# Shared experts with their weights stationary and the tokens of two tiles moving

## The edit

The up matmuls of the shared experts have the unit's weights stationary (128 by 128 pieces) and the tokens of two tiles moving (256 columns), so the hidden tile comes out with the hidden columns on its partitions, and is not transposed. A unit on two tiles takes two slots: half of its up matmuls in each. Its silu, product and high and low halves are done once for 256 columns; its down matmuls for the first tile run in the slot after the second, those for the second tile in the slot behind that. The banks of PSUM are dealt anew (one for the experts' output rows), tokens for the shared experts are loaded in half chunks, the shared weights are split in halves, one a slot. The slots are all unrolled, and the raw expert weights have three buffers instead of four. Waits for the last shared work stand in the attention, and the last two down products between its first scores.

```diff
+CHUNK_SLOT = {2 * q + a: 2 * NS * q - 1 + a for q in range(PAIRS) for a in range(2)}
+
+
+def out_slot(v):
+
+    return 2 * NS * (v // 2 + 1) + 1 + v % 2
...
-            eraw = sb("eraw", [P, 4, WCOLS], phase=middle)
+            eraw = sb("eraw", [P, 3, WCOLS], phase=middle)
             sraw = [sb("sraw0", [P, WCOLS], phase=middle)]
-            xtile = sb("xtile", [P, DC, P], phase=middle)
+            xtile = sb("xtile", [P, 2, 2 * P], phase=middle)
+            sraw.append(sb("sraw1", [P, WCOLS], phase=middle))
             xg = sb("xg", [P, 4, XROW], phase=middle)
             ew_r = [sb("ew_r0", [P, 2, WCOLS], F32R, middle)]
-            xst_r = sb("xst_r", [P, 2, DC, P], F32R, middle)
-            xT_r = sb("xT_r", [P, 2, 2, DC, P], F32R, middle)
+            xst_r = sb("xst_r", [P, 2, DC, 2 * P], F32R, middle)
+            hT_r = sb("hT_r", [P, 2, 2 * P], F32R, middle)
+            hs = sb("hs", [P, 2 * P], phase=middle)
...
+            def load_chunk(c):
+                q, a = c // 2, c % 2
+                for b in range(2):
+                    sp.dma_start(xtile[:, b, :].rearrange("p (t n) -> p t n", n=P),
+                                 xT_dram[2 * q:2 * q + 2, :, 2 * a + b, :].rearrange("t p n -> p t n")).then_inc(xtile_in, 16)
...
+            def shared_high(u, half):
+                if half == 0:
+                    act.wait_ge(sw_in[u % 2], 16 * (u // 2 + 1))
+                    if u == 1:
+                        act.wait_ge(v_out, 16 * NCH)
+                        for b in range(NBITS):
+                            act.wait_ge(bits_out[b], bits_stored(b))
+                cols = PARTS[half]
+                act.activation(sw_r[u][:, 0, cols], sraw[u % 2][:, cols], ACT.Copy).then_inc(sw_high, 1)
...
+            def chunk_high(c):
+                q, a = c // 2, c % 2
+                act.wait_ge(xtile_in, 32 * (c + 1))
+                at_least(act, sx_ps, 2 * NS * q - 1 + a)
+                act.activation(xst_r[:, 0, 2 * a:2 * a + 2], xtile[:, :, :], ACT.Copy).then_inc(st_high, 1)
...
+            def shared_silu(k):
+                act.wait_ge(sx_ps, 2 * (k + 1))
+                at_least(act, hT_low[1], k)
+                act.activation(hs[:, :], psum[:, 2, 0:2 * P], ACT.Silu).then_inc(silu_ok[1], 1)
+
+            def hidden_high(s):
+                act.wait_ge(hT_ps, s + 1)
+                at_least(act, y_ps, s)
+                act.activation(h_r[:, 0], psum[:, 4, 0:P], ACT.Copy).then_inc(hT_high[0], 1)
+
+            def shared_hidden_high(k):
+                act.wait_ge(h_ok[1], k + 1)
+                at_least(act, sh_ps, 2 * k)
+                act.activation(hT_r[:, 0], hs[:, :], ACT.Copy).then_inc(hT_high[1], 1)
...
-            def step(base, f, i):
-                s = base + f
-                expert = not isinstance(s, int) or s < FULL
-                more = not isinstance(s, int) or s + 1 < FULL
-                if more:
-                    expert_high(s + 1, f + 1, UP, eup_exp, gu_ps[0])
-                if expert:
-                    silu(0, s)
-                if f:
-                    hidden_high(1, s - 1)
-                if more:
-                    tokens_high(s + 1, f + 1)
-                if f:
-                    rows_out(s - 1, f - 1)
-                if more:
-                    expert_high(s + 1, f + 1, DOWN, edn_high, y_ps)
-                first = isinstance(s, int) and s == 0
-                if isinstance(s, int) and 0 < s < NS - 1:
-                    shared_high(s + 1)
-                silu(1, s)
-                if expert:
-                    hidden_high(0, s)
-                if first:
-                    shared_high(1)
+            def step(s):
+                k, phase = s // 2, s % 2
+                if s + 1 < FULL:
+                    expert_high(s + 1, UP, eup_exp, gu_ps)
+                if s < FULL:
+                    silu(s)
+                if s + 1 < FULL:
+                    tokens_high(s + 1)
+                if phase == 0 and k:
+                    shared_hidden_high(k - 1)
+                if s:
+                    rows_out(s - 1)
+                if s + 1 < FULL:
+                    expert_high(s + 1, DOWN, edn_high, y_ps)
+                for c in range(1, 2 * PAIRS):
+                    if s == CHUNK_SLOT[c]:
+                        chunk_high(c)
+                if s and k + 1 < NS:
+                    shared_high(k + 1, phase)
+                if phase:
+                    shared_silu(k)
+                if s < FULL:
+                    hidden_high(s)
+                if s == 0:
                     signs(NG - 1)
-                if f == NS - 1 and (not isinstance(s, int) or s + 1 < SLOTS):
-                    tile_high(i + 1)
-
-            slot_steps(step, lambda n: act.Fori(1, 1 + n))
+                    shared_high(1, 0)
+
+            for s in range(SLOTS):
+                step(s)
+            shared_hidden_high(UNITS - 1)
...
-            def transpose_hidden(kind, s):
-                pe.wait_ge(h_ok[kind], s + 1)
-                at_least(pe, hT_low[kind], s)
-                pe.transpose(psum[:, 3 + kind, 0:P], hb[:, kind, :], ident[:, :]).then_inc(hT_ps[kind], 1)
...
+            def transpose_hidden(s):
+                pe.wait_ge(h_ok[0], s + 1)
+                at_least(pe, hT_low[0], s)
+                pe.transpose(psum[:, 4, 0:P], hb[:, :], ident[:, :]).then_inc(hT_ps, 1)
...
+            def up_shared(s):
+                k, a = s // 2, s % 2
+                if a == 0:
+                    if k < NS:
+                        pe.wait_ge(sw_low, 2 * (k + 1))
+                    at_least(pe, h_ok[1], k)
+                if k % NS == 0:
+                    pe.wait_ge(st_low, k // NS * 2 + a + 1)
+                for d in (2 * a, 2 * a + 1):
+                    for j in range(2):
+                        part = slice((2 * d + j) * F, (2 * d + j + 1) * F)
+                        mm = in_parts(psum[:, 2 + j, 0:2 * P], [sw_r[k % NS][:, b, part] for b in range(2)],
+                                      [xst_r[:, b, d, :] for b in range(2)], d == 0, d == DC - 1)
+                mm.then_inc(sx_ps, 1)
+
+            def down_shared(j):
+                k, t = j // 2, j % 2
+                u, v = k % NS, k // NS * 2 + t
+                pe.wait_ge(hT_low[1], k + 1)
                 if u == 0:
-                    at_least(pe, sh_read, tile)
-                in_parts(psum[:, 7, :], [h_r[:, 1, a, :] for a in range(2)], [down(sw_r[u][:, b]) for b in range(2)],
-                         u == 0, u == NS - 1).then_inc(sh_ps, 1)
+                    at_least(pe, sh_read, v - 1)
+                in_parts(psum[:, 6 + t, :], [hT_r[:, b, t * P:(t + 1) * P] for b in range(2)],
+                         [down(sw_r[u][:, b]) for b in range(2)], u == 0, u == NS - 1).then_inc(sh_ps, 1)
...
-            def step(base, f, i):
-                s = base + f
-                expert = not isinstance(s, int) or s < FULL
-                if expert:
+            def step(s):
+                if s < FULL:
                     pe.wait_ge(x_low, s + 1)
                     pe.wait_ge(eup_low, s + 1)
-                    up(0, s, xT_r[:, f % 2], ew_r[f % 2])
-                if isinstance(s, int) and s == 1:
+                    up(s)
+                if s == 1:
                     pe.wait_ge(qk_read, 2 * NCH * DC)
-                if f:
-                    down_expert(s - 1, f - 1)
-                    transpose_hidden(1, s - 1)
-                u = f % NS
-                tile = i if f < NS else i + 1
-                if not isinstance(s, int) or s + 1 < FULL:
-                    transpose_tokens(s + 1, f + 1)
-                if u == 0:
-                    pe.wait_ge(st_low, tile + 1)
-                if isinstance(s, int) and s < NS:
-                    pe.wait_ge(sw_low, s + 1)
-                up(1, s, xst_r, sw_r[u])
-                if f:
-                    down_shared(s - 1, f - 1, i)
-                if expert:
-                    transpose_hidden(0, s)
-
-            slot_steps(step, lambda n: pe.Fori(1, 1 + n))
-            transpose_hidden(1, SLOTS - 1)
-            down_shared(SLOTS - 1, SLOTS - 1, NT - 1)
+                if s:
+                    down_expert(s - 1)
+                if s + 1 < FULL:
+                    transpose_tokens(s + 1)
+                up_shared(s)
+                if s >= 2:
+                    down_shared(s - 2)
+                if s < FULL:
+                    transpose_hidden(s)
+
+            for s in range(SLOTS):
+                step(s)
...
+            scores(0, 0)
+            pe.wait_ge(h_ok[1], UNITS)
+            scores(0, 1)
+            down_shared(SLOTS - 2)
+            down_shared(SLOTS - 1)
+            for n in range(2, AHEAD):
...
+            def shared_hidden(k):
+                dve.wait_ge(silu_ok[1], k + 1)
+                dve.tensor_tensor(hs[:, :], psum[:, 3, 0:2 * P], hs[:, :], ALU.mult).then_inc(h_ok[1], 1)
+
+            def hidden_low(s):
```

(177 more changed lines are left out.)

202 lines of the change are left out of this document (83 added, 119 removed).

## The computation

```python
def _L0_ffn_ref(x, Wr, router_bias, affinity, te_W1, te_b1, te_W2, te_b2, Wg, Wu, Wd, Sg, Su, Sd):
    ...
    topk_scores = topk_scores / (topk_scores.sum(-1, keepdims=True) + 1e-08)
    combine = jnp.zeros((n, E), x.dtype).at[jnp.arange(n)[:, None], topk_idx].add(topk_scores)
    g = jnp.einsum('nd,edf->enf', flat, Wg)
    u = jnp.einsum('nd,edf->enf', flat, Wu)
    h = jax.nn.silu(g) * u
    hw = h * combine.T[:, :, None]
    out = jnp.einsum('enf,efd->nd', hw, Wd)
    for i in range(Sg.shape[0]):
        sh = jax.nn.silu(flat @ Sg[i]) * (flat @ Su[i])
        out = out + sh @ Sd[i]
    return out.reshape(b, t, d)
x = L0_attn_x
xn = _layernorm(x, axis=-1)
x = x + _L0_attn_ref(xn, ...) + _L0_ffn_ref(xn, ...)
```

## The kernel as it stood

| what | us |
|---|---|
| median of 3 runs | 1126.24 (1124.03 to 1126.34) |
| the profiled execution | 1124.0, span 1122.0 |
| TensorE busy | 1085.0 (97%) |
| VectorE busy | 907.3 (81%) |
| ScalarE busy | 888.4 (79%) |
| TensorE busy in 560 to 680 us of the span | 120.00 of 120, granted clock 1.00 |
| VectorE, ScalarE busy in the same stretch | 97.28, 87.74 |
| DMA engines busy in the same stretch | 0.86, 293 GB/s |

### One profiled run, no edit

The page is one execution under the profiler, slowest core; times in us unless marked ns, Lnnn a source line. Parts: engine busy times, 40 slices in busy tenths (PEclk is TensorE's granted clock), DMA queues, the critical chain, the costliest instruction groups (busy, mean ns, idle before and its releaser), DMA issues.

```text
span 1122.0 us, 23193 instructions
## 1 busy us (share of the span) xinstructions
PE 1085.0 (97%) x7040; PEld 886.8 (79%) x7070; DVE 907.3 (81%) x1747; ACT 888.4 (79%) x1585; POOL 342.6 (31%) x346
## 2 busy tenths in 40 slices
PE   6999998999999999999999999999979999999998
PEld 4787887889999999999999999999955555555555
DVE  7779998897887788788778878877857877888877
ACT  4786998877777777777777777777769999999997
POOL 2100013333333333333333333333208788800000
PEclk9999999899999999999999999999989999999999
DMA  9813055889888888888898898888759899811401
GB/s 357 263 59 96 20 204 186 330 287 317 283 289 301 300 290 271 320 288 277 301 307 285 280 310 290 278 311 296 246 182 202 156 156 165 132 34 48 142 1 38
DMA packets 97040, 249.57 MB, mean 222 GB/s; under 512 B 11553, under 2 KB 32161, under 8 KB 96609
## 3 DMA queue, kind: packets, MB, share of 16 engines
q1 hardware_dynamic: 77616, 194.72, 50.5%
q0 software_dynamic: 19376, 54.24, 19.9%
HBM read 189.88 MB, written 59.05 MB: 222 GB/s over the span
## 4 chain that ended last, share of the span: by engine, by line
PE 82%; ACT 8%; issue 3%; DVE 2%; DMA 1%; ACTq 0%; DVEq 0%
PE psum L938 69%; PE psum L1078 5%; PE psum L1168 4%; ACT ph L906 3%; PE psum L1091 2%; ACT pf L904 2%; DMA sraw<-wshared 1%; PE psum L981 1%; PE psum L1171 1%; DVE sw_r L1482 0%; PE psum L1194 0%; ACT osb L894 0%; ACT v_r L884 0%; DVE pl L1597 0%; ACT bits L648 0%
## 5 line engine op out<-in xcount | busy, mean ns | idle before, releaser
L1477 DVE TENSOR_TENSOR ew_r<-eraw,ew_r 128x1024 fp32r<-128x1024 f32 (+1 forms) x254 | 243.1, 957 | 73.2 <-ACT ew_r L779 62.5
L938 PE MATMUL psum<-ph,v_r 128*65 128x512 f32 (+3 forms) x640 | 217.7, 389 | 0.4
L1597 DVE TENSOR_TENSOR pl<-pf,ph 128x1024 fp32r<-128x1024 f32 (+1 forms) x160 | 176.2, 1117 | 51.4 <-ACT ph L906 48.5
L779 ACT ACTIVATE ew_r<-eraw 128x1024 fp32r<-128x1024 f32 (+1 forms) x254 | 214.0, 843 | 2.8 <-issue 2.8
L938 PE MATMUL psum<-sw_r,xst_r 128*128 128x256 f32 x1536 | 215.6, 290 | 0.4
L543 POOL COPY idx_now<-table 128x1 uint32 (+1 forms) x127 | 75.7, 596 | 458.4 <-DVE chosen L1498 326.5
L938 PE MATMUL psum<-ew_r,xT_r 128*128 128x256 f32 x1524 | 214.5, 291 | 0.3 <-DVE xT_r L1487 0.3
L938 PEld LDWEIGHTS psum<-ew_r,xT_r 128*128 128x128 f32 x1524 | 191.3, 192 | 12.2 <-DVE xT_r L1487 0.5
L938 PEld LDWEIGHTS psum<-sw_r,xst_r 128*128 128x128 f32 x1536 | 192.3, 191 | 1.8 <-DVE sw_r L1482 1.7
L545 POOL DMA_INDIRECT xg<-xn_dram,idx_now x127 | 138.8, 1093 | 98.8 <-POOL idx_now L543 95.4
L809 ACT ACTIVATE h_r<-psum 128x128 fp32r<-128x128 f32 x255 | 70.7, 277 | 122.7 <-PE psum L1091 122.7
(11 more groups left out here) (169 smaller groups left out, 1589.1 us busy)
## 6 DMA issues: line engine op xcount, KB each, us to landing
eraw<-wexperts SPq DMA_DIRECT2D x127, 768.0 KB, 6.8
y_dram<-ysb SPq DMA_DIRECT2D x127, 256.0 KB, 5.3
sraw<-wshared SPq DMA_DIRECT2D x8, 768.0 KB, 7.5
v_dram<-vals SPq DMA_DIRECT2D x4, 1040.0 KB, 4.6
vraw<-v_dram SPq DMA_DIRECT2D x8, 520.0 KB, 7.8
reg_b<-x SPq DMA_DIRECT2D x4, 1024.0 KB, 9.7
xn_dram<-reg_b SPq DMA_DIRECT2D x4, 1024.0 KB, 6.7
xT_dram<-xnT SPq DMA_DIRECT2D x16, 256.0 KB, 4.0
```

The costliest lines, as they stand in the source:

```text
L779: act.activation(ew_r[f % 2][:, 0, cols], eraw[:, f % 4, cols], ACT.Copy).then_inc(done, 1)
L938: mm = pe.matmul(dst, lhs[a], rhs[b], start=first and n == 0, stop=last and n == 2)
L1477: dve.tensor_tensor(ew_r[f % 2][:, 1, cols], eraw[:, f % 4, cols], as_f32(ew_r[f % 2][:, 0, cols]), ALU.subtract).then_inc(done, 1)
L1597: dve.tensor_tensor(pl[:, n % 4, :, o:CH], pf[:, n % 4, :, o:CH], as_f32(ph[:, n % 4, :, o:CH]), ALU.subtract).then_inc(p_low, 1)
```

## Measured

The kernel now needs 5.6% more time.

| | before | changed |
|---|---|---|
| median, us | 1126.29 (1124.03 to 1126.35, 4 runs) | 1190.17 (1181.74 to 1194.66, 4 runs) |
| ratio | | 1.0564, 95% interval 1.0503 to 1.0624: slower |
| span of the profiled execution | 1122.0 | 1192.9 |

The page of the changed kernel: its span, the busy times and the slices (29.8 us each).

The account below looks back on a forecast made before the run. TensorE was taken to bound the slots; per pair, 0.22 us saved on transposes and a 0.9 us stall gave plus 0.68, plus 43 us over 64 pairs, start and end cancelling: 1168 us predicted, range 1144 to 1181.

Parts of the forecast that it names:

- a stall in every second slot: Even slots' shared down matmuls: TensorE, ready at 607.90, starts at about 608.8 behind VectorE's low half; a 0.9 us stall.
- the transposes saved: Shared hidden tile's transpose leaves TensorE: 0.11 us a slot, 14 us at most over 128 slots.
- the start and the end of the slots cancel: Start: ScalarE waits for the bits' stores, a few us more; end: last shared matmuls overlap first scores, a few less.
- TensorE bounds the slots: Between the projections and the attention, TensorE never idles in a slot; a slot takes 4.91 us.
- The subtraction of 256 columns: VectorE's new subtraction for the shared low half: between 0.28 and 0.69 us, estimated 0.42.
- Sum per pair: Per pair of slots: minus 0.22 plus 0.9, so plus 0.68 us; over 64 pairs plus 43 us.
- Three raw weight buffers instead of four still give a load two slots: Raw expert weight loads in the slots: three buffers still give a load two slots, 9.8 us.

## Looking back

### Why the prediction was right in kind and too small

**The main cause of the outcome** is the order of VectorE's work. The changed kernel took 1190.2 us against 1126.3 because, in every second slot, TensorE's shared down matmuls wait for the low half of the shared hidden tile, which VectorE makes (in one operation for 256 columns) only behind the gathered tokens' low half and the routing share of the same slot. Such a slot takes 5.59 us against 4.80 for the others. With this order alone undone (and ScalarE's with it) the kernel took 1158.3 us, and with it undone in a kernel whose token loads were early, 1122.1 instead of 1167.5; the kernel before, with only its own low half put behind those two, took 1203.0 us (one run). **A second cause**, about a third of the loss, was not forecast: a load of tokens issued in the slot that uses them, 22.7 us, as a second buffer showed (1167.5 us). With both undone 1122.1 us are left, against 1123.9 for the kernel before in the same session.

The forecast was 1168 us, from a stall in every second slot less the transposes saved, and nothing else. Two of its steps failed: it had no term for the token loads, and it let the start and the end of the slots cancel. With the second buffer, the kernel without its late loads took 1167.5 us, beside the forecast; but that is in part luck. In its profile the slots from 2 to 126 grew by 33.6 us and not 43, and start and end by 10.7 and not 0. (The forecast's own sum, 1126 plus 43, is 1169.)

Point by point:

- *TensorE bounds the slots, and one transpose less saves 0.11 us a slot: right.* With the order undone and the token loads early, a slot takes 4.81 us instead of 4.92. Over 124 slots that is 13.6 us, near the 14 forecast at most.
- *The low half now ends behind the moment at which TensorE is ready, 0.9 us in every second slot: right mechanism, a little oversized.* In the trace the down matmuls start 0.69 us late, and hold TensorE 0.12 us longer as their first weights can't be loaded ahead: about 0.8. The subtraction of 256 columns took 0.42 us, as estimated. Sum per pair plus 0.56, forecast plus 0.68; over the slots 35 us, forecast 43. The Trainium skill, page "TensorE: Matmul & The Clock Gate", section "Architectural detail: the array is 16× 32×32, not 1× 128×128", says that ScalarE's and VectorE's queues are strict FIFO while TensorE can pull weight loads ahead. This trace agrees: hT_r's inputs are ready at 602.81 (602.40 plus 0.41 on ScalarE) and VectorE, in order, gets to it at 603.34.
- *The start costs a few us more, the end a few us less, and the two cancel: this step failed at the end.* The start cost 6.4 us (before it may write the second shared unit, ScalarE waits 4.79 us for the store of the attention's binarised bits; with that wait moved to a later unit the time fell by 6.3 us). The end cost 8.0 us instead of giving any back. The attention's first matmul did come sooner after the slots, by 1.8 us (8.2 us after the last slot's transpose before, 6.5 after). But the last partial sums were stored later, GpSimd began to add the experts' rows 8 us later, and VectorE then waited 8.9 us for it, some 165 us after the attention's first matmul. With the last products ahead of the attention the kernel that has the order undone and the token loads early became 5.1 us faster. The overlap was seen on TensorE and not followed to who reads its result.
- *The missing term: the tokens' loads.* The forecast had nothing for them and gave no reason. The shared experts' tokens come in half chunks through one buffer; the second (odd) half for two tiles waits until the buffer is free, is issued in slot 16, 32 and so on behind an expert's weights, and is used in the same slot. In the slot from 462.10 us of the changed kernel's trace it landed 7.3 us after its issue; seven slots took 1.6 to 5.4 us longer, 22.9 us in all. Without these late loads the kernel took 1167.5 us, inside the forecast's range; with them 1190.2, above its upper bound of 1181. The Trainium skill, page "DMA: Bandwidth & Descriptors", section "Queues, rings and completion order", says that on each DMA engine descriptors are consumed in ring order. That fits a load of 256 KB that lands 7.3 us after its issue behind 768 KB (whose median from issue to landing is 6.1 us here); no run here issued the two in the other order.
- *Three raw weight buffers instead of four still give a load two slots: right.* With the order undone and the token loads early, slots of 4.81 us showed 2.0 us of waits on TensorE from 290 to 817 us, with three buffers.
- *The gains do not add.* The order alone, undone in the changed kernel, was worth 31.9 us; undone with the tokens' loads already early, 45.4. With the late loads left in, undoing the order made the seven long slots 8.8 us longer: 2.6 us of longer waits on TensorE, since it came to them earlier, and 6.2 us of slower matmuls behind them, at a granted clock of 0.80 to 0.83 in all seven slots instead of in three.

What stays open: why the changed kernel's runs spread over 13 us, and with it some us of what the order alone was worth; and how the 8.0 us at the end divide between VectorE's wait and the slower matmuls behind it.

### What to carry to other kernels

When an engine that bounds the kernel waits in order, read for each product it makes where in the slot its last operand is made, and by whose queue; moving one operation of 0.3 to 0.4 us past two others, on a VectorE that was 75 to 81% busy, cost 32 to 78 us here. Then list every transfer of the new schedule with the slot in which it is issued and the slot in which it is used: one that shares both needs a second buffer. An overlap at the end of a stage is worth only what its result's reader lets it be.

### What the runs showed of the hardware

TensorE's granted clock fell during or behind some of its waits. The changed kernel's single wait of 8.9 us in the attention ends at 1061.51 us. From 1055 to 1060 the granted clock was 0.54, and from 1060 to 1065 it was 0.50, that is the level of 1.2 GHz; in the next 5 us it was 0.94, so most of them ran at 2.4 GHz. The columns are the stretch and its length, busy us of PE, PEld, DVE, ACT and POOL, the granted clock, and DMA.

```profile
1055.00:1060.00 5.00, 0.00 (x0) 0.00 (x0) 0.96 (x1) 0.00 (x0) 0.00 (x0) 0.54 0.55 80
1060.00:1065.00 5.00, 3.49 (x12) 2.36 (x13) 4.79 (x6) 1.34 (x2) 0.00 (x0) 0.50 0.00 0
1065.00:1070.00 5.00, 4.93 (x25) 2.56 (x25) 3.55 (x4) 3.27 (x5) 0.00 (x0) 0.94 0.00 0
```

With the order undone, a wait of 2.65 us on TensorE for a token load was followed by a granted clock of 0.79 over 618 to 626 us, and the twelve up matmuls in it held TensorE for 2.37 us instead of 1.51 (from 620.54 to 622.91):

```profile
617.04 0.63 ACT L810 ACTIVATE xst_r<-xtile 128x512 fp32r<-128x512 f32 x1 [3.01 <-DMA xtile<-xT_dram]
...
618.70 1.34 PE L962 MATMUL psum<-ew_r,h_r 128*128 128x512 f32 x3 [2.65 <-issue]
...
620.54 2.53 PE L962 MATMUL psum<-xst_r,sw_r 128*128 128x256 f32 x12
...
622.91 0.85 PE L962 MATMUL psum<-sw_r,hT_r 128*128 128x512 f32 x3
```

The stalls of 0.7 us in every second slot of the changed kernel left the clock at 1.00 (480 to 560 us). So did its four waits of 1.4 to 2.5 us for token loads, while with the order undone waits of 2.0 to 3.5 us were each followed by slower matmuls.
